# The row maximum first on VectorE, and the tail's weight work a batch earlier

### Which function is being tuned?

```python
x = x + xattn(layernorm(x), ctx_1024)      # x: 16 x 64 x 256, ctx_1024: 16 x 1601 x 256, 8 heads of 64
x = x + attn(layernorm(x))                 # 16 heads of 16, causal over the 64 rows
x = x + ffn(layernorm(x))                  # 256 -> 1024 -> 256

def xattn(x, context):
    q, k, v = x @ Wq, context @ Wk, context @ Wv          # split into heads
    attn = softmax(q @ k.T * 64 ** -0.5)
    return (attn @ v) @ Wo + bo

def attn(h):
    q, k, v = h @ Wq.T + bq, h @ Wk.T + bk, h @ Wv.T + bv  # split into heads
    return (softmax(causal(q @ k.T / sqrt(16))) @ v) @ Wo.T + bo

def weight_quant(w):
    scale = 1.0 / clip(mean(abs(w)), 1e-5, None)
    return clip(round(w * scale), -1.0, 1.0) / scale

def act_quant(x):
    scale = 127.0 / clip(max(abs(x), axis=-1), 1e-5, None)
    return clip(round(x * scale), -128.0, 127.0) / scale

def ffn(x):
    g = act_quant(x) @ weight_quant(w_gate).T
    u = act_quant(x) @ weight_quant(w_up).T
    h = square(relu(g)) * u
    return act_quant(h) @ weight_quant(w_down).T
```

### What does the change do?

On VectorE `row_max` moves in tile 9: ahead of the query splits in even batches, between the score and the shift in odd ones. The squares 0 and 1 of the tail's weights move from the start of the last batch into tiles 9 and 11 (ScalarE) and 10 and 12 (VectorE, before GpSimd) of the batch before. The weight sums move from tiles 2 to 8 of the last batch to tiles 7 and 8 of the one before and tiles 1, 2, 8 and 9 of the last. The key masks and bias move from behind the last batch to tile 6 of the one before. On the transfer queue the last batch's transfers (its last context block) go ahead of the wait for, and the load of, `w_down`.

```diff
--- before.py
+++ after.py
@@ -418,9 +418,9 @@
             batch(NB - 2, False, True)
             sp.wait_ge(pv_ok, (NB - 2) * NT + 8)
             load_ffn(1, "w_up")
+            batch(NB - 1, False, False)
             sp.wait_ge(acc_turned, (NB - 1) * KD)
             load_ffn(2, "w_down")
-            batch(NB - 1, False, False)
             sp.wait_ge(n_lo_ok, NB * NG)
             sp.dma_start(bo2_bc, a["aBo"].partition_broadcast(P)).then_inc(ld_bo2, 16)
             sp.wait_ge(sq_lo_ok, 1)
@@ -514,8 +514,6 @@
                                    ct_hi_f[:, n * 4 * D:(n + 1) * 4 * D].bitcast(F32), ALU.subtract
                                    ).then_inc(sq_lo_ok, 1)
 
-            split_square(0, 0)
-            split_square(1, 1)
             batch(NB - 1, 1, False, False)
             pool.wait_ge(n_lo_ok, NB * NG)
             pool.memset(raw_n_f[:, 0:VW], 0.0).then_inc(zero_v, 1)
@@ -645,6 +643,8 @@
                         split_n(b, t - 1, not starts(b))
                     if more_n and t in (7, 11):
                         split_n(b + 1, (t - 7) // 4, True)
+                    if last and par == 0 and t in (9, 11):
+                        split_square((t - 9) // 2, (t - 9) // 2)
                     if not more_n and t == 6:
                         heads_in(0)
                     if not more_n and t == 11:
@@ -894,7 +892,22 @@
                 dve.tensor_tensor(h_in[1], src, h_in[0].bitcast(F32), ALU.subtract).then_inc(T["heads_lo"], 1)
 
 
-            W_SUM_AT = {2: (0, 0), 3: (0, 1), 4: (1, 0), 5: (1, 1), 7: (2, 0), 8: (2, 1)}
+            W_SUM_AT = {7: (0, 0), 8: (0, 1), NT + 1: (1, 0), NT + 2: (1, 1), NT + 8: (2, 0), NT + 9: (2, 1)}
+
+            def split_square(n, slot_):
+                dve.wait_ge(sq_hi_ok, n + 1)
+                dve.tensor_tensor(ct_lo_f[:, n * 4 * D:(n + 1) * 4 * D], sq_raw[:, slot_, :],
+                                  ct_hi_f[:, n * 4 * D:(n + 1) * 4 * D].bitcast(F32), ALU.subtract
+                                  ).then_inc(sq_lo_ok, 1)
+
+            def key_masks():
+                dve.wait_ge(masks_ok, 6)
+                dve.tensor_reduce(own2[:, :], own[:, :].rearrange("p (a j) -> p j a", j=2), AX.X, ALU.add).then_inc(own2_ok, 1)
+                dve.wait_ge(ld_b, 48)
+                dve.wait_ge(own2_ok, 1)
+                for o in range(KD):
+                    dve.tensor_scalar(bias_k2[:, o, :], own2[:, :], bias_qkv[:, 1, o:o + 1], None, ALU.mult
+                                      ).then_inc(biask_ok, 1)
 
             def batch(b, par, pair, more, last=False):
 
@@ -902,11 +915,15 @@
                 for t in range(NT):
                     if t == 0 and not starts(b):
                         normalise(b - 1, 1 - par)
+                    if more_n and par == 0 and t == 9:
+                        row_max(b + 1)
                     for kind, x, y, i in pieces(par, t, more, last):
                         if kind == "score":
                             take_scores(b + x, par if x == 2 else 1 - par, y, pair, i, bank(i))
                         else:
                             split_qp(pair + 1, x, y, bank(i)).then_inc(bank_free, 1)
+                    if more_n and par == 1 and t == 9:
+                        row_max(b + 1)
                     if t < NT - 3:
                         shift(b, par, t + 3)
                     elif more_n:
@@ -917,16 +934,18 @@
                         take_heads(pair - 1, t - 4, move_pair)
                     if par == 0 and t == 6 and more:
                         place_q(pair + 1)
-                    if more_n and t == 9:
-                        row_max(b + 1)
+                    if last and NT * par + t in W_SUM_AT:
+                        n, half = W_SUM_AT[NT * par + t]
+                        dve.wait_ge(ld_f[n], 16)
+                        dve.tensor_reduce(w_abs[:, n, half:half + 1], w_raw[n][:, half * F:(half + 1) * F], AX.X,
+                                          ALU.add, apply_absolute_value=True).then_inc(wabs_ok, 1)
+                    if last and par == 0 and t == 6:
+                        key_masks()
+                    if last and par == 0 and t in (10, 12):
+                        split_square((t - 10) // 2, (t - 10) // 2)
                     if not more_n:
                         if t == 6:
                             heads_in(0)
-                        if t in W_SUM_AT:
-                            n, half = W_SUM_AT[t]
-                            dve.wait_ge(ld_f[n], 16)
-                            dve.tensor_reduce(w_abs[:, n, half:half + 1], w_raw[n][:, half * F:(half + 1) * F], AX.X,
-                                              ALU.add, apply_absolute_value=True).then_inc(wabs_ok, 1)
                         if t == 11:
                             dve.wait_ge(wsum_ok, 1)
                             dve.tensor_reduce(w_sum[:, :], score_ps[1][:, 0:6].rearrange("p (n h) -> p n h", h=2),
@@ -1166,12 +1185,6 @@
                 if pf is not None:
                     add_ffn(pf)
 
-            dve.wait_ge(masks_ok, 6)
-            dve.tensor_reduce(own2[:, :], own[:, :].rearrange("p (a j) -> p j a", j=2), AX.X, ALU.add).then_inc(own2_ok, 1)
-            dve.wait_ge(ld_b, 48)
-            dve.wait_ge(own2_ok, 1)
-            for o in range(KD):
-                dve.tensor_scalar(bias_k2[:, o, :], own2[:, :], bias_qkv[:, 1, o:o + 1], None, ALU.mult).then_inc(biask_ok, 1)
             weights_q(0)
             split_acc(NB - 1, 1, 0, move_ps)
             split_acc(NB - 1, 1, 1, max_ps)
```

### What did one profiled run look like?

How to read it: one execution, slowest core, us unless ns; L and a number is a source line. 1 busy time by engine, 2 the same in 40 slices (tenths; PEclk the granted TensorE clock), 3 DMA queues, 4 the chain that set the end, 5 groups by cost and what they waited for, 6 DMA issues and landing times.

```text
span 900.8 us, 16567 instructions
## 1 busy us (share of the span) xinstructions
PE 823.3 (91%) x5746; PEld 711.6 (79%) x5746; DVE 487.0 (54%) x907; ACT 594.8 (66%) x976; POOL 530.6 (59%) x379
## 2 busy tenths in 40 slices
PE   5899999999999999999999999999999886877875
PEld 2668888888888888888888888898889785665663
DVE  5445545545554455555554555455545486576653
ACT  3458677757775777677677767776776775546633
POOL 3367677756775768586858766777675981202100
PEclk9999899989998999999999999999999999989977
DMA  7222213222222222221314140413133220000000
GB/s 241 71 63 72 89 53 94 74 74 71 77 73 73 73 73 73 73 83 62 99 47 114 55 119 26 119 50 96 46 100 97 71 79 1 2 1 12 12 12 13
DMA packets 51233, 61.57 MB, mean 68 GB/s; under 512 B 6896, under 2 KB 37888, under 8 KB 51200
## 3 DMA queue, kind: packets, MB, share of 16 engines
q1 hardware_dynamic: 51200, 61.13, 22.3%
HBM read 60.07 MB, written 1.05 MB: 68 GB/s over the span
## 4 chain that ended last, share of the span: by engine, by line
PE 79%; DVE 10%; issue 4%; ACT 3%; POOL 2%; DMA 1%; DVEq 0%; SPq 0%; POOLq 0%; ACTq 0%
PE low L1224 32%; PE high L1258 29%; PE low L1211 3%; PE low L1278 2%; PE high L1346 2%; PE high L1441 2%; PE low L1269 2%; PE low L1386 1%; DVE nmax_a L1033 1%; PE low L1240 1%; DVE prob L848 1%; PE low L1469 1%; POOL pt_lo L460 1%; DVE row_top L841 1%; PE low L1414 1%
## 5 line engine op out<-in xcount | busy, mean ns | idle before, releaser
L460 POOL TENSOR_TENSOR pt_lo<-prob,pt_hi 128x512 fp32r<-128x512 f32 (+1 forms) x208 | 269.9, 1299 | 195.0 <-ACT pt_hi L599 194.4
L1258 PE MATMUL high<-cn_hi,pt_hi 128*128 128x258 f32 (+1 forms) x832 | 246.0, 296 | 6.3 <-POOL pt_lo L460 3.8
L1258 PE MATMUL high<-cn_lo,pt_hi 128*128 128x256 f32 (+1 forms) x832 | 238.2, 286 | 0.0
L1258 PE MATMUL high<-cn_hi,pt_lo 128*128 128x258 f32 (+1 forms) x832 | 237.9, 286 | 0.0
L835 DVE TENSOR_TENSOR top<-low,top 128x512 f32<-128x512 f32 (+1 forms) x176 | 121.6, 691 | 208.2 <-ACT prob L587 208.1
L587 ACT ACTIVATE prob<-low 128x512 f32<-128x512 f32 x192 | 114.9, 599 | 150.6 <-PE low L1224 145.9
L1258 PEld LDWEIGHTS high<-cn_hi,pt_hi 128*128 128x128 f32 (+1 forms) x832 | 161.6, 194 | 18.8 <-POOL pt_lo L460 5.1
L1258 PEld LDWEIGHTS high<-cn_hi,pt_lo 128*128 128x128 f32 (+1 forms) x832 | 161.8, 195 | 4.6
L1258 PEld LDWEIGHTS high<-cn_lo,pt_hi 128*128 128x128 f32 (+1 forms) x832 | 161.4, 194 | 0.0
L848 DVE TENSOR_TENSOR prob<-prob,low 128x512 f32<-128x512 f32 (+1 forms) x208 | 140.4, 677 | 2.3 <-PE low L1240 2.3
L599 ACT ACTIVATE pt_hi<-prob 128x512 fp32r<-128x512 f32 (+1 forms) x208 | 131.6, 633 | 12.6 <-PE high L1258 3.7
(11 more groups left out here) (188 smaller groups left out, 992.8 us busy)
## 6 DMA issues: line engine op xcount, KB each, us to landing
raw_t<-in_ctx_t SPq DMA_DIRECT2D x48, 512.0 KB, 3.6
raw_n<-in_ctx_nat SPq DMA_DIRECT2D x48, 512.0 KB, 3.8
raw_t<-in_ctx_t SPq DMA_DIRECT2D x16, 65.0 KB, 1.9
raw_n<-in_ctx_nat SPq DMA_DIRECT2D x16, 65.0 KB
xs<-in_x SPq DMA_DIRECT2D x2, 512.0 KB, 4.0
prob<-in_w_gate SPq DMA_DIRECT2D x1, 1024.0 KB, 4.8
prob<-in_w_up SPq DMA_DIRECT2D x1, 1024.0 KB, 5.9
prob<-in_w_down SPq DMA_DIRECT2D x1, 1024.0 KB, 5.4
```

What stands on the lines that cost most here:

```text
L460: pool.tensor_tensor(pt_lo[0:n, at, :], prob[0:n, par, t, :], pt_hi[0:n, at, :].bitcast(F32), ALU.subtract).then_inc(pt_lo_ok, 1)
L1258: last = pe.matmul(acc_ps[j][:, 0:w], p_t[0:n, h, j * P:(j + 1) * P], c_n[0:n, t, 0:w], start=(t == 0 and i == 0), stop=(t == NT - 1 and i ...
```

### What were the times without the change?

| what | before |
|---|---|
| time, median of 3 runs (lowest to highest) | 898.54 us (897.53 to 901.05) |
| the profiled execution: time, span | 902.6 us, 900.8 us |
| mean granted clock of TensorE | 0.964 |
| PE busy | 823.3 us (91%) |
| PEld busy | 711.6 us (79%) |
| ACT busy | 594.8 us (66%) |
| POOL busy | 530.6 us (59%) |
| DVE busy | 487.0 us (54%) |
| chain that ended last, by engine | PE 79%, DVE 10%, issue 4%, ACT 3%, POOL 2%, DMA 1% |

### Did it help?

About level: a run takes 0.33% less time than it did.

| what | before | after |
|---|---|---|
| time, median of 20 runs each | 899.95 us | 896.49 us |
| ratio, 95% interval | | 0.9967 [0.9954, 0.998] |
| span of the profiled execution | 900.8 us | 894.5 us |
| DVE busy | 487.0 us (54%) | 496.9 us (56%) |
| POOL busy | 530.6 us (59%) | 526.1 us (59%) |

The change takes 3.0 us off (0.33%), where 14.6 us were forecast. The profiled span of before lies at the upper end of its runs, so the 6.3 us between the two spans are more than the change brings.

What follows compares the result with a forecast made beforehand. TensorE was taken to bound fifteen of sixteen batches, GpSimd to pace the last. Row maximum 4.3, clock falls 3.5, last batch 6.5 and key bias 0.3 sum to 14.6 us off: 884 us, range 876 to 891.

Steps and rivals of the forecast that it cites:

- Within 0.5%: The forecast's case of a time within 0.5% of the kernel before, chance 0.05; faster had 0.93, slower 0.02.
- the row maximum: Even batches, VectorE: put first, it runs during the fold, so 0.61 us leaves the chain in seven batches, 4.3 us.
- two falls of the clock fewer: Behind the spread's wait: a gap of 1.1 us, not 1.7, should drop the clock to 0.50 twice less, 3.5 us.
- the last batch: GpSimd sets the pace there: squares (4.66 us) and context transfer (4.97 us) leave the chain, 6.5 of 9.6 us kept.
- its way to slower: VectorE's in-order queue: squares (4.66 us) and a weight's transfer wait (4.97 us) delay shifts, giving 904 us; slower 0.02.
- the key bias: Its 1.09 us in the chain probably hides behind another wait, so moving it gains 0.3 us.
- the tail's term: The 6.5 us forecast for the last batch from moving the weight squares and the context transfer.

### Why was the prediction wrong?

The direction and half of the mechanism held; one term of the sum was wrong altogether. The forecast was 14.6 us off (884 us, range 876 to 891), the change took 3.0 us off (896.49 against 899.95 us, ratio 0.9967 [0.9954, 0.998]). "Within 0.5%" had been given a chance of 0.05.

**Right: the row maximum, 4.3 us.** The step was that the maximum's 0.61 us leaves the chain in seven even batches, as the last shift still holds the spread. TensorE's wait for the spread fell from 12.6 to 8.0 us (7.1 us with the maximum's move alone), and the shift now releases it.

**Right, if rough: two falls of the clock fewer, 3.5 us.** The step was that a gap of 1.1 us lets the granted clock fall to half less often than one of 1.7 us. The batches of the kernel before lost about 12 us of full clock in one trace (0.17, 0.15, 0.13 and 0.05 below full over 20, 23, 26 and 35 us) and about 5.4 us in another (0.09, 0.07 and 0.07 below over 20, 26 and 25 us); the changed kernel lost 1.8 us in one (0.09 over 20 us) and, at 1.00 in every even batch, none that shows in the other. That is four and three falls against one and none, 3.6 to 12 us of full clock; the two falls forecast (3.5 us) lie at the low end, and how many there are varies from run to run. With the maximum's move alone the kernel took 894.0 us in one comparison (ratio 0.9906 [0.9877, 0.9935]) and 894.91 us in another (0.9932 [0.9908, 0.9956]): 8.5 and 6.1 us off, around the 7.8 us of these two terms; with falls that vary so much, part of that closeness is luck.

**Wrong: the last batch, 6.5 us.** The step that failed was to keep 6.5 of the 9.6 us that the squares (4.66 us on GpSimd) and the transfer (4.97 us) held in the chain. The tail's move alone measured 902.08 us against 901.24 (ratio 1.001 [0.9992, 1.0029]), and with the maximum and the batch's last shift both moved ahead 886.55 us with the tail's move (ratio 0.983 [0.9803, 0.9857]) and 883.91 us without it (0.9827 [0.9804, 0.985]). It gives nothing, and this is the main cause of the small outcome. There are three reasons.

- The work did not get cheaper by leaving GpSimd; it had to wait for GpSimd. VectorE's second square took 4.61 us where the first took 1.22 us, and the low part of the heads 4.32 us (1.93 us before), each ending 1.1 us behind GpSimd's run of splits. In that time VectorE could not release the next batch: TensorE waited 4.6 us for the normalisation behind the square, 2.4 us before. That it is the wait and not the work was shown by giving the square an input from PSUM, which leaves this weight's low part out of the computation: the same amount of VectorE work then took 1.21 us beside the same GpSimd work, TensorE's wait fell to 1.3 us, and the kernel was about 5 us faster than the changed one (ratio 0.9913 against 0.9967). The prediction had named VectorE's queue as its way to slower, but for a price of work (4.66 us) and a load, at a chance of 2%; it missed that two engines' inputs can exclude each other.
- The transfer was not alone in its place. With only the load order changed the kernel took 898.37 us (ratio 0.9993 [0.9976, 1.0011]), and the last stage 34.2 us against 34.3: behind the transfer VectorE had its weight sums (1.13 us each in the chain) and its split of the heads (2.23 us), which took its place at once. The length of a wait in the chain of one trace is not what its removal gives: here 4.97 us gave nothing.
- A moved weight sum got in the way. Its 1.13 us stand in front of the row maximum of the last even batch, and TensorE waits for the spread once more: 13.4 us for 12.6 with the maximum in its old place, 8.0 us for 7.1 in its new one.

**Right but small: the key bias, 0.3 us.** The quantising that follows the bias also needs ScalarE's rounding of a weight, which in the trace of before ended 0.3 us ahead of the bias; in the changed kernel the quantising starts as the rounding ends. No run moved the bias alone.

**Outside the sum: the start-up.** It took 57.3 us in the first trace of the kernel before and 60.7 us in the second, 60.7 and 61.3 us in the changed kernel's. The 57.3 us ran at a granted clock of 0.97, the others at 0.89. It made the two profiled spans differ by something that is not the change.

**Open.** With the tail's term at nothing, the 6.1 to 8.5 us that the maximum's move gave alone should have been left, and 3.0 us (3.4 us in a second comparison) were measured. The moved weight sum accounts for about 0.9 us of that. The stages that the change hardly touches gave some back at a lower clock: the tail took 160.9 and 162.0 us (0.89 and 0.88) in two traces of the kernel before, 162.1 and 164.3 us (0.88 and 0.86) in two of the changed one. Whether that is chance, and whether the maximum and the tail's move hinder each other beyond it, is not shown.

The mechanism also shows what would have been worth doing. With the last shift moved ahead as well the kernel took 886.55 us, the spread no longer held TensorE up (0.9 us in all), and every even batch ran at a granted clock of 1.00; with, in addition, the two long splits on GpSimd behind its last probability split, and GpSimd held back until VectorE's mean was done, 879.75 us (ratio 0.9781 [0.9761, 0.98] to the kernel before).

### What carries over to other kernels?

Before work is moved from GpSimd to VectorE, or put beside it, look at where its inputs lie: with both in SBUF it can wait for GpSimd's run of instructions to end, and its price is then the rest of that run, not its own 1.2 us. When an instruction stands in the chain as the releaser of a wait, look at what else the same wait needs: here the shift, once the maximum was out of the way, was worth as much or more (7 to 12 us) than the maximum that the profile named (6.1 to 8.5 us). And a transfer that stands last in one trace's chain may have another engine of equal length right behind it.

### What did the hardware show that was not expected?

- A VectorE instruction with two SBUF inputs waited not only for the GpSimd instruction that was running but for all that followed it without a gap: two more behind one that was about to end (a 4.61 us square), and the rest of a run of three (4.32 us). The Trainium skill's "SBUF — State Buffer", section "🔬 SBUF: two separate sides", speaks of a lock held for the whole instruction; that a queue without gaps keeps it was shown only by these runs.
- A VectorE operation on 128x3 elements took 6.03 us beside two GpSimd subtractions and a memset, where it took 0.17 us in the trace of before, and 0.34 us once GpSimd was made to wait for it. In the changed kernel it took 1.33 us, beside the memset.
- The other way round, VectorE's 1.22 us square made two GpSimd splits of 1.29 us each take 3.63 us.
- The granted clock fell to 0.50 behind gaps of 1.7 us in only some of the even batches (four and three of seven), and in different ones in two traces of the same program; with gaps of about 1.0 us in one and none of seven in two traces of the changed kernel; with no gap, the last shift too being moved ahead, none of the seven fell in three kernels (1.00 from the first to the last spread).
